# Squares of the last output rows by bank, a merge group in two parts, and stores placed between them

## The chip, the cores and the metric

The kernel runs on one core of one Trainium2 chip. The metric is the device time of one execution in microseconds (us). Five engines have queues of their own: PE (matrix products), DVE (vector work), ACT (activations), POOL (general work and software-made DMAs) and SP (DMA issues alone). They meet only through semaphores.

## The reference

An input x of 16 batches of 512 rows and 256 columns passes four blocks, each of which adds to x what it makes of the row-normalised x:

1. an RWKV block (time mixing with a recurrence along the rows, then channel mixing),
2. a mixture of experts: each of the first 1,024 rows (batches 0 and 1) goes to two of eight experts, two products with a GELU between them, and the two results are added with weights,
3. a gated linear recurrence, whose result is multiplied by an output matrix and divided by its root mean square by row,
4. the same mixture of experts again.

What the change touches is the end of blocks 3 and 4:

```
# block 3
out = hs @ W_out.T
rms = rsqrt(mean(out * out, axis=-1, keepdims=True) + 1e-6)
x = x + out * rms * gamma
# block 4, for rows that have experts
x = x + ys[slot0] * weight0 + ys[slot1] * weight1 + bias
```

Only batches 0 and 1 have expert rows. For the other batches block 4 adds the bias alone.

## The kernel before

The work on one batch is cut into steps (norms, transposes, products, recurrences). Each engine runs a list of such steps that is written out by hand, turn by turn (turn_first, turn_0 to turn_16), so that the steps of several batches and the tiles of the experts lie between each other. An engine takes its list strictly in order. A step first waits on semaphores of the steps that it needs. `Steps` counts them: `steps(name, names, runs)` is one semaphore with a place for each named event of each run, and `await_step` waits for such an event.

`ORDER` is the order in which batches go through block 3; p counts along it. Batches 0 and 1 are at p = 5 and 6, so that their second mixture of experts can be worked off (tiles 20 to 39) while the batches 7 to 15 still pass blocks 1 and 3. The last batch, p = 15, ends when the last expert tile is already done.

The end of the lists is what the change is about.

- PE, `rec_products(p)`: the output product of block 3. A batch has 512 rows, so four row chunks of 128; `rows` makes 2 matmul calls for each of them into `rows_t` and attaches its mark to the last call. `rows_t` is two PSUM banks, row chunks 0 and 1 in the first, 2 and 3 in the second.
- ACT, `sums_of_squares(p)`: waits for that mark (`rproj`), then squares the four row chunks one after the other and sums each row (`ssq`).
- DVE, `mean_square(p)`: the mean of the squares (`msq`). For p = 15 ACT then makes the inverse root by two small steps, Ln and Exp (`last_pow`).
- DVE, `finish(p)`: scales `rows_t` by the inverse root and gamma into `fo`. `residual(p)` adds it to the batch's rows, for p = 14 and 15 on DVE.
- POOL, `picking(1, 0)` and `picking(1, 1)`: 16 indirect DMAs (gathers), two for each of the eight row chunks of batches 0 and 1, that fetch the experts' results into `picked`, in the order of the row chunks.
- DVE, `merge(f, b)`: for the four row chunks of batch b, waits for the chunk's two gathers and adds the two results with their weights to the rows `xf`, so two instructions for a chunk. `merge(1, 0)` stands ahead of `mean_square(15)`, `merge(1, 1)` is the last step of DVE's list.
- POOL, `merge_bias(f, b)`: adds the bias to the rows of batch b by an accumulating DMA, in turns 11 and 12.
- SP, `store(p)`: stores a batch's rows, 512 KB; and, after all turns, four stores of two row chunks each (256 KB) for batches 0 and 1, each behind its merges. The kernel ends when SP has seen all stores land.

Of the kernel before, what the change touches and what calls it, by code (L numbers as in the profile page):

```python
# [11 lines left out]
B, T, D = 16, 512, 256  # L12
P = 128
DC = D // P
TC = T // P
# [3 lines left out]
NB = 2  # L19
# [80 lines left out]
def await_step(eng, steps, run, name):  # L100

    if run < 0:
        return
    eng.wait_ge(steps.sem, steps.count(min(run, steps.runs - 1), name))
# [13 lines left out]
def numbered(name, n):  # L118
    return [f"{name}{k}" for k in range(n)]
# [21 lines left out]
def set_of(p):  # L141
    return int(p in SECOND_SET)
# [6 lines left out]
def hybrid_kernel(nc, x, vecs, bias_row, gamma_row, w_key, w_value, w_recept, w_output, f_w_key, f_w_recept,  # L149
                  f_w_value, w_r_t, w_i_t, w_out_t, expert_weights, expert_indices, w1, w2, out):  # L150
    ctx = ExitStack()
    with ctx:
# [6 lines left out]
        def steps(name, names, runs):  # L159
            return Steps(sem(name), names, runs)  # L160
# [21 lines left out]
        gwo = sb("gwo", [P, DC, D])  # L182
# [62 lines left out]
        rec_sets = [recurrence_set(space, cv_parts1), recurrence_set(timely, cv_parts2)]  # L245
# [52 lines left out]
        rows_t = psum[:, 0:2, :].rearrange("p a (b n) -> p (a b) n", n=D)  # L298
# [25 lines left out]
        out_stored = [sem(f"out_stored{n}") for n in range(3)]  # L324
# [65 lines left out]
        squares = steps("squares", numbered("q", DC), len(SQUARES))  # L390
        rec_om = steps("rec_om", ["om"], B)
        rec = steps("rec", ["h0", "h1"], B)
        rproj = steps("rproj", ["o"], B)
        sumsq = steps("sumsq", numbered("s", TC), B)
        fin = steps("fin", ["ms"] + numbered("f", TC), B)
        fin_pow = steps("fin_pow", ["p"], B - 1)
# [40 lines left out]
        def rows_of(b):  # L437
            return xf[:, TC * b:TC * (b + 1), :] if b < NB else rows_ring[:, (b - NB) % NX]
# [5 lines left out]
        def without_experts(p):  # L444

            return sum(b >= NB for b in ORDER[:p + 1]) - 1
# [17 lines left out]
        def _(sp):  # L464
# [82 lines left out]
            def store(p):  # L547
                if p < B - 2:
                    sp.wait_ge(res.sem, res.count(p, "o"))
                else:  # L550
                    sp.wait_ge(res_last.sem, res_last.count(0, f"o{p}"))
                sp.dma_start(out[ORDER[p]].rearrange("(c p) d -> p c d", p=P), rows_of(ORDER[p]))\
                    .then_inc(out_stored[without_experts(p) % 3], 16)

            def turn_first():
                pass
# [155 lines left out]
            def turn_16():  # L712
                load_first(38)
                load_first(39)
                load_second(39)
                store(12)
                store(13)
                store(14)
                store(15)

            turn_first()
            turn_0()
# [13 lines left out]
            turn_14()  # L736
            turn_15()
            turn_16()
            for b in range(NB):
                for c in range(0, TC, 2):  # L740
                    await_step(sp, merged, 1, f"q{TC * b + c + 1}")
                    sp.dma_start(out[b, c * P:(c + 2) * P].rearrange("(c p) d -> p c d", p=P), rows_of(b)[:, c:c + 2])\
                        .then_inc(out_stored[(B - NB + b) % 3], 16)
            for n in range(3):
                halves = sum((B - NB + b) % 3 == n for b in range(NB))
                sp.wait_ge(out_stored[n], 16 * (len(range(n, B, 3)) + halves))
# [2 lines left out]
        def _(pool):  # L749
# [110 lines left out]
            def merge_bias(f, b):  # L860
                pool.wait_ge(experts_hat.sem, experts_hat.count(f, f"h{NCH - 1}"))
                if (f, b) == (0, 0):
                    pool.wait_ge(bias_spread, TC * 16)
                pool.dma_start(rows_of(b).rearrange("p c d -> p (c d)"), bias_rows, accum_op=ALU.add).then_inc(biased.sem, 16)
# [222 lines left out]
            def turn_11():  # L1087
                norm_power(1)
                keep2(10)
                keep1(11)  # L1090
                scaled_input(7)
                gather(NT)
                merge_bias(1, 1)
                norm1(12)
                mean_power(7)
                gather(NT + 1)
                norm3(8)
                residual(7)
                next_gather(11, 'b')
                next_gather(11, 'c')  # L1100
                keep2(11)
                norm3(9)
                norm2(11)
                scaled_input(8)
                mean_power(8)

            def turn_12():
                keep1(12)
                combine(10)
                keep3(8)  # L1110
                residual(8)
                next_gather(11, 'd')
                next_gather(12, 'b')
                norm1(13)
                norm3(10)
                keep3(10)
                merge_bias(1, 0)
                keep3(9)
                scaled_input(9)
                norm2(12)  # L1120
                next_gather(12, 'c')
                next_gather(12, 'd')
                mean_power(9)
                residual(9)
# [82 lines left out]
        def _(act):  # L1207
# [148 lines left out]
                nc.scalar.activation(s.om[:], s.om[:], ACT.Exp, scale=0.5).then_inc(root.sem, 1)  # L1356

            def sums_of_squares(p):
                act.wait_ge(rproj.sem, rproj.count(p, "o"))
                await_step(act, fin, p - 1, "ms")  # L1360
                for c in range(TC):
                    if c:
                        act.wait_ge(sumsq.sem, sumsq.count(p, f"s{c - 1}"))
                    nc.scalar.activation(square[:], rows_t[:, c, :], ACT.Square, accum_out=ssq[:, c:c + 1])\
                        .then_inc(sumsq.sem, 1)
# [921 lines left out]
        def _(pe):  # L2287
# [20 lines left out]
            def rows(dst, src, w, chunks, st, tokens=range(TC)):  # L2308
                for k in tokens:
                    for c in range(chunks):  # L2310
                        last = nc.tensor.matmul(dst[:, k, :], src[:, c, k * P:(k + 1) * P], w[:, c, :],  # L2311
                                                start=c == 0, stop=c == chunks - 1)
                last.then_inc(st.sem, 1)
# [105 lines left out]

            def rec_products(p):  # L2420
                pe.wait_ge(rec.sem, rec.count(p, "h1"))
                rows(rows_t, rec_sets[set_of(p)].hs, gwo, DC, rproj)

            def tile_in(n):
                pe.wait_ge(gathered[n % 2], 16 * (n // 2 + 1))
# [854 lines left out]
        def _(dve):  # L3280
# [291 lines left out]
            def mean_square(p):  # L3572
                dve.wait_ge(sumsq.sem, sumsq.count(p, f"s{TC - 1}"))
                nc.vector.tensor_scalar(msq[:], ssq[:], 1.0 / D, EPS_RMS, ALU.mult, ALU.add).then_inc(fin.sem, 1)

            def finish(p):
                s = rec_sets[set_of(p)]
                if p < B - 1:
                    dve.wait_ge(fin_pow.sem, fin_pow.count(p, "p"))
                else:  # L3580
                    dve.wait_ge(last_pow.sem, last_pow.count(0, "p"))
                dve.wait_ge(rproj.sem, rproj.count(p, "o"))
                for c in range(TC):
                    nc.vector.scalar_tensor_tensor(s.fo[:, c, :], rows_t[:, c, :], rms[:, c:c + 1], gamma[:],
                                                   ALU.mult, ALU.mult).then_inc(fin.sem, 1)
# [77 lines left out]
                    nc.vector.tensor_scalar(xfn[:, c, :], xf[:, c, :], negmean[3][:, c:c + 1], rstd[3][:, c:c + 1],  # L3663
                                            ALU.add, ALU.mult).then_inc(experts_hat.sem, 1)

            def merge(f, b):
                for c in range(TC * b, TC * (b + 1)):
                    dve.wait_ge(picks[c], 16 * TOPK * (f + 1))
                    await_step(dve, biased, f, f"b{b}")
                    for k in range(TOPK):  # L3670
                        if k:
                            await_step(dve, merged, f, f"p{c}")
                        nc.vector.scalar_tensor_tensor(xf[:, c, :], picked[:, c, k, :], choice_w[:, c, k:k + 1], xf[:, c, :],
                                                       ALU.mult, ALU.add).then_inc(merged.sem, 1)
# [609 lines left out]
            def turn_16():  # L4284
                recur(13)
                second_differences(15)
                channel_mix_key(15)
                channel_mix_high(15)
                channel_mix_low(15)
                channel_mix_receptance(15)  # L4290
                gated_values(14)
                third_stats(14)
                mean_square(13)
                dve.wait_ge(mixture.sem, mixture.count(B - 1, 'out'))
                nc.vector.memset(rec_sets[1].xc[:, :, 0:3], 0.0).then_inc(cols_made, 1)
                finish(13)
                taps(14)
                split_taps(14)
                scales(14)
                gated_input(14)  # L4300
                scaled_input(14)
                recur(14)
                gated_values(15)
                combine_last()
                third_stats(15)
                mean_square(14)
                finish(14)
                residual(14)
                taps(15)
                split_taps(15)  # L4310
                scales(15)
                gated_input(15)
                scaled_input(15)
                recur(15)
                merge(1, 0)
                mean_square(15)
                finish(15)
                residual(15)
                merge(1, 1)

            turn_first()
            turn_0()
# [51 lines left out]
```

## Time and profile before

| what | value |
|---|---|
| time, median of 3 runs | 1249.63 us (1249.07 to 1250.15) |
| profiled execution, time | 1251.48 us |
| its span, first to last instruction | 1249.6 us |
| granted TensorE clock, mean | 0.977 |
| PE busy | 1164.1 us (93%) |
| DVE busy | 901.8 us (72%) |
| ACT busy | 778.0 us (62%) |
| POOL busy | 567.9 us (45%) |
| HBM read, written | 140.16 MB, 16.27 MB |

The profile is of one execution, recorded by the chip's profiler. Its span begins with the first instruction, and all times of rows are counted from there; the execution's own time is 1.9 us longer. Register, branch, semaphore and DMA-issuing instructions are not counted as busy. The granted clock is given as a share of TensorE's higher level (2.4 GHz); 0.50 is its lower level, 1.2 GHz.

### The profile page before, as it was taken

The page shows a single profiled execution, that of the slowest core. Times are in us where ns is not written, and L with a number is a line of the kernel's source. Part 1 is how long each engine was busy: PE and PEld are TensorE (multiplying, and loading weights), DVE is VectorE, ACT ScalarE, POOL GpSimd, SP SyncE. Part 2 cuts the span into 40 slices and gives each one's busy share as a digit, 9 for nine tenths or more (in the row PEclk, how much of TensorE's full clock was granted, in tenths as well). Part 3 has the DMA queues.
Part 4 walks back from the last instruction along what each step waited for, and adds up shares of the span by engine and source line. Part 5 has one row for each costly group of instructions (what it writes and reads, how often), then busy time and mean ns, then how long its engine had stood idle before and what let it go on. Part 6 is the DMA issues. An engine that isn't in the chain of part 4 may idle for free. (4 is left out here: it accounts for less than half of the span.)

```text
span 1249.6 us, 17613 instructions
## 1 busy us (share of the span) xinstructions
PE 1164.1 (93%) x5992; PEld 962.9 (77%) x5992; DVE 901.8 (72%) x1539; ACT 778.0 (62%) x1170; POOL 567.9 (45%) x533
## 2 busy tenths in 40 slices
PE   5399999999999999999988998999999999999982
PEld 2278888888787878878877877878878878788871
DVE  7899987668745776775989887779767836474344
ACT  3565664666645757566567877567677646583633
POOL 6256733535253152652687626528263632334024
PEclk9699999999999999999999998999999999999996
DMA  8002256736667485566342134677555675745643
GB/s 224 17 18 51 35 171 170 208 105 170 191 168 221 128 200 171 162 178 191 92 98 61 34 82 113 188 203 200 141 142 162 181 201 167 193 154 148 182 147 114
DMA packets 115624, 180.64 MB, mean 145 GB/s; under 512 B 10312, under 2 KB 86736, under 8 KB 115536
## 3 DMA queue, kind: packets, MB, share of 16 engines
q1 hardware_dynamic: 94720, 124.46, 30.7%
q0 software_dynamic: 15056, 49.83, 20.6%
q10 hardware_dynamic: 5760, 5.25, 1.2%
q8 instruction: 48, 0.79, 0.3%
q14 instruction: 40, 0.33, 0.1%
HBM read 140.16 MB, written 16.27 MB: 125 GB/s over the span
## 5 line engine op out<-in xcount | busy, mean ns | idle before, releaser
L2400 PE MATMUL psum<-fwv,hid 128*128 128x256 f32 x1024 | 238.9, 382 | 0.1
L2400 PEld LDWEIGHTS psum<-fwv,hid 128*128 128x128 f32 x1024 | 191.6, 191 | 29.1 <-issue 2.7
L803 POOL TENSOR_TENSOR rstd<-varis,half_neg 128x4 f32<-128x4 f32 x64 | 93.0, 1453 | 248.6 <-DVE varis L3322 197.2
L2441 PEld LDWEIGHTS psum<-xst,ew 128*128 128x128 f32 x1024 | 123.3, 192 | 6.4 <-ACT xst L1371 1.6
L2441 PE MATMUL psum<-xst,ew 128*128 128x128 f32 x1024 | 125.4, 276 | 1.2 <-ACT xst L1371 0.6
L2449 PE MATMUL psum<-ew,hidt 128*128 128x256 f32 x512 | 116.3, 380 | 1.6 <-ACT hidt L1384 1.3
L807 POOL TENSOR_SCALAR xhat<-rows_ring,negmean,rstd 128x256 f32<-128x256 f32 x104 | 104.4, 1013 | 15.0 <-PE psum L2293 8.7
L2449 PEld LDWEIGHTS psum<-ew,hidt 128*128 128x128 f32 x512 | 96.3, 190 | 16.2 <-ACT hidt L1384 2.5
L1384 ACT ACTIVATE hidt<-psum 128x512 f32<-128x512 f32 x80 | 47.8, 597 | 96.0 <-PE psum L2441 84.8
L927 POOL DMA_INDIRECT xs<-xf_rows,token_of_slot x40 | 50.9, 1272 | 118.2 <-PE psum L2429 103.1
L1286 ACT ACTIVATE hid<-psum 128x512 f32<-128x512 f32 x128 | 74.8, 593 | 47.0 <-PE psum L2304 33.9
L2304 PE MATMUL psum<-halves,kw_hi 128*128 128x512 f32 x360 | 102.9, 408 | 0.4 <-ACT timely L1259 0.3
L2304 PE MATMUL psum<-xfk_hi,fwk_hi 128*128 128x512 f32 x256 | 90.2, 434 | 6.2 <-ACT hid L1286 6.0
L3541 DVE SCALAR_TENSOR_TENSOR space<-space,vec 128x512 f32<-128x512 f32 x90 | 63.2, 771 | 35.4 <-ACT space L1307 35.4
L2304 PE MATMUL psum<-xfk_hi,fwk_lo 128*128 128x512 f32 x256 | 81.4, 399 | 0.0
L2304 PE MATMUL psum<-parts,fwk_hi 128*128 128x512 f32 x256 | 80.8, 397 | 0.0
L1290 ACT ACTIVATE hid<-hid 128x512 f32<-128x512 f32 x128 | 77.6, 627 | 3.0 <-ACT ys L1392 2.0
L2304 PEld LDWEIGHTS psum<-halves,kw_hi 128*128 128x128 f32 x360 | 67.0, 190 | 16.1 <-issue 0.8
L2293 PE MATMUL psum<-ident,xhat 128*128 128x128 f32 x360 | 48.8, 280 | 28.6 <-DVE xhat L3514 19.8
L2304 PE MATMUL psum<-parts,gw_hi 128*128 128x512 f32 x256 | 70.8, 398 | 3.5 <-DVE parts L3343 2.2
L2311 PE MATMUL psum<-gwo,space 128*128 128x256 f32 x240 | 57.4, 394 | 17.2 <-DVE space L3569 17.2
L2311 PE MATMUL psum<-wo,dec 128*128 128x256 f32 x256 | 60.8, 392 | 9.3 <-DVE dec L3486 9.1
(340 smaller groups left out, 2581.9 us busy)
## 6 DMA issues: line engine op xcount, KB each, us to landing
ew<-in_w SPq DMA_DIRECT2D x64, 1024.0 KB, 6.0
ew<-in_w SPq DMA_DIRECT2D x64, 512.0 KB, 5.1
rows_ring<-bias_rows POOLq DMA_DIRECT2D x28, 512.0 KB, 5.7
rows_ring<-in_x SPq DMA_DIRECT2D x14, 512.0 KB, 6.4
rows_ring<-y POOLq DMA_DIRECT2D x14, 512.0 KB, 5.5
out<-rows_ring SPq DMA_DIRECT2D x14, 512.0 KB, 6.7
rows_ring<-sf POOLq DMA_DIRECT2D x13, 512.0 KB, 4.6
rows_ring<-space POOLq DMA_DIRECT2D x12, 512.0 KB, 5.1
```

The source lines that it names most:

```text
L803: pool.tensor_tensor(dst, src, half_neg[:, 0:src.shape[1]], ALU.pow).then_inc(done, 1)
L807: pool.tensor_scalar(dst[:, c, :], src[:, c, :], negmean[n][:, c:c + 1], rstd[n][:, col0 + c:col0 + c + 1], ALU.add, ALU.mult).then_inc(st ...
L927: pool.indirect_dma_start(out=xs[n % 2][:], out_offset=None, in_=xf_rows, in_offset=bass.IndirectOffsetOnAxis(ap=token_of_slot[:, t:t + 1] ...
L1286: nc.scalar.activation(hid[:, j % NHID, :], ring[f"f{j}"], ACT.Relu).then_inc(relu.sem, 1)
L1290: nc.scalar.activation(hid[:, j % NHID, :], hid[:, j % NHID, :], ACT.Square).then_inc(sq.sem, 1)
L2293: last = nc.tensor.transpose(bank_t[:, c, k * P:(k + 1) * P], src[:, k, c * P:(c + 1) * P], ident[:])
L2304: last = nc.tensor.matmul(dst, w[a][:, c, m * P:(m + 1) * P], src[b][:, c, :], start=n == 0, stop=n == len(terms) - 1)
L2311: last = nc.tensor.matmul(dst[:, k, :], src[:, c, k * P:(k + 1) * P], w[:, c, :], start=c == 0, stop=c == chunks - 1)
L2400: last = nc.tensor.matmul(rows4[:, k, :], hid[:, j % NHID, k * P:(k + 1) * P], fwv[:, j, :], start=j == 0 and k % 2 == 0, stop=j == FC - 1 ...
L2441: last = nc.tensor.matmul(bank_e[:, j * P:(j + 1) * P], ew1[:, c, at:at + P], xst[:, c, :], start=c == 0, stop=c == DC - 1)
L2449: last = nc.tensor.matmul(bank_e[:, 0:D], hidt[:, j, :], ew2[:, j, :], start=j == 0, stop=j == FC - 1)
L3541: nc.vector.scalar_tensor_tensor(s.cv[:, c, :], s.xc[:, c, j:j + T], col(f"conv{j}", c), s.cv[:, c, :], ALU.mult, ALU.add).then_inc(conv.s ...
```

## The change

Five edits, all at the end of the lists.

1. The output product of the last batch is made in two calls of `rows`, one for each PSUM bank, each with a mark of its own (`rproj_last`, o0 and o1). ACT waits for o0 before squares 0 and 1 and for o1 before squares 2 and 3; `finish(15)` waits for o1.
2. `merge` can do a part of its row chunks. Row chunks 0 and 1 of batch 1 are merged right behind `merge(1, 0)`, ahead of `mean_square(15)`; chunks 2 and 3 stay at the end.
3. The stores of the merged rows are no longer behind all turns of SP's list. Three of the four half stores stand ahead of the last batch's store, the fourth behind it.
4. `merge_bias(1, 0)` and `merge_bias(1, 1)` change places on POOL.
5. `rproj` loses its last run to `rproj_last`.

```diff
--- before.py
+++ after.py
@@ -390,7 +390,8 @@
         squares = steps("squares", numbered("q", DC), len(SQUARES))
         rec_om = steps("rec_om", ["om"], B)
         rec = steps("rec", ["h0", "h1"], B)
-        rproj = steps("rproj", ["o"], B)
+        rproj = steps("rproj", ["o"], B - 1)
+        rproj_last = steps("rproj_last", numbered("o", TC // 2), 1)
         sumsq = steps("sumsq", numbered("s", TC), B)
         fin = steps("fin", ["ms"] + numbered("f", TC), B)
         fin_pow = steps("fin_pow", ["p"], B - 1)
@@ -552,6 +553,11 @@
                 sp.dma_start(out[ORDER[p]].rearrange("(c p) d -> p c d", p=P), rows_of(ORDER[p]))\
                     .then_inc(out_stored[without_experts(p) % 3], 16)
 
+            def store_merged(b, c):
+                await_step(sp, merged, 1, f"q{TC * b + c + 1}")
+                sp.dma_start(out[b, c * P:(c + 2) * P].rearrange("(c p) d -> p c d", p=P), rows_of(b)[:, c:c + 2])\
+                    .then_inc(out_stored[(B - NB + b) % 3], 16)
+
             def turn_first():
                 pass
 
@@ -716,7 +722,11 @@
                 store(12)
                 store(13)
                 store(14)
+                store_merged(0, 0)
+                store_merged(0, 2)
+                store_merged(1, 0)
                 store(15)
+                store_merged(1, 2)
 
             turn_first()
             turn_0()
@@ -736,11 +746,6 @@
             turn_14()
             turn_15()
             turn_16()
-            for b in range(NB):
-                for c in range(0, TC, 2):
-                    await_step(sp, merged, 1, f"q{TC * b + c + 1}")
-                    sp.dma_start(out[b, c * P:(c + 2) * P].rearrange("(c p) d -> p c d", p=P), rows_of(b)[:, c:c + 2])\
-                        .then_inc(out_stored[(B - NB + b) % 3], 16)
             for n in range(3):
                 halves = sum((B - NB + b) % 3 == n for b in range(NB))
                 sp.wait_ge(out_stored[n], 16 * (len(range(n, B, 3)) + halves))
@@ -1090,7 +1095,7 @@
                 keep1(11)
                 scaled_input(7)
                 gather(NT)
-                merge_bias(1, 1)
+                merge_bias(1, 0)
                 norm1(12)
                 mean_power(7)
                 gather(NT + 1)
@@ -1114,7 +1119,7 @@
                 norm1(13)
                 norm3(10)
                 keep3(10)
-                merge_bias(1, 0)
+                merge_bias(1, 1)
                 keep3(9)
                 scaled_input(9)
                 norm2(12)
@@ -1356,9 +1361,12 @@
                 nc.scalar.activation(s.om[:], s.om[:], ACT.Exp, scale=0.5).then_inc(root.sem, 1)
 
             def sums_of_squares(p):
-                act.wait_ge(rproj.sem, rproj.count(p, "o"))
+                if p < B - 1:
+                    act.wait_ge(rproj.sem, rproj.count(p, "o"))
                 await_step(act, fin, p - 1, "ms")
                 for c in range(TC):
+                    if p == B - 1:
+                        act.wait_ge(rproj_last.sem, rproj_last.count(0, f"o{c // 2}"))
                     if c:
                         act.wait_ge(sumsq.sem, sumsq.count(p, f"s{c - 1}"))
                     nc.scalar.activation(square[:], rows_t[:, c, :], ACT.Square, accum_out=ssq[:, c:c + 1])\
@@ -2419,7 +2427,11 @@
 
             def rec_products(p):
                 pe.wait_ge(rec.sem, rec.count(p, "h1"))
-                rows(rows_t, rec_sets[set_of(p)].hs, gwo, DC, rproj)
+                if p < B - 1:
+                    rows(rows_t, rec_sets[set_of(p)].hs, gwo, DC, rproj)
+                else:
+                    for k in range(0, TC, 2):
+                        rows(rows_t, rec_sets[set_of(p)].hs, gwo, DC, rproj_last, (k, k + 1))
 
             def tile_in(n):
                 pe.wait_ge(gathered[n % 2], 16 * (n // 2 + 1))
@@ -3579,7 +3591,10 @@
                     dve.wait_ge(fin_pow.sem, fin_pow.count(p, "p"))
                 else:
                     dve.wait_ge(last_pow.sem, last_pow.count(0, "p"))
-                dve.wait_ge(rproj.sem, rproj.count(p, "o"))
+                if p < B - 1:
+                    dve.wait_ge(rproj.sem, rproj.count(p, "o"))
+                else:
+                    dve.wait_ge(rproj_last.sem, rproj_last.count(0, f"o{TC // 2 - 1}"))
                 for c in range(TC):
                     nc.vector.scalar_tensor_tensor(s.fo[:, c, :], rows_t[:, c, :], rms[:, c:c + 1], gamma[:],
                                                    ALU.mult, ALU.mult).then_inc(fin.sem, 1)
@@ -3663,8 +3678,8 @@
                     nc.vector.tensor_scalar(xfn[:, c, :], xf[:, c, :], negmean[3][:, c:c + 1], rstd[3][:, c:c + 1],
                                             ALU.add, ALU.mult).then_inc(experts_hat.sem, 1)
 
-            def merge(f, b):
-                for c in range(TC * b, TC * (b + 1)):
+            def merge(f, b, part=range(TC)):
+                for c in (TC * b + k for k in part):
                     dve.wait_ge(picks[c], 16 * TOPK * (f + 1))
                     await_step(dve, biased, f, f"b{b}")
                     for k in range(TOPK):
@@ -4313,10 +4328,11 @@
                 scaled_input(15)
                 recur(15)
                 merge(1, 0)
+                merge(1, 1, range(2))
                 mean_square(15)
                 finish(15)
                 residual(15)
-                merge(1, 1)
+                merge(1, 1, range(2, TC))
 
             turn_first()
             turn_0()
```

## Rows read from the trace of the kernel before

**Rows 1.** Chain that ended last, final links: start us, length us, engine, line.

```profile
1231.38 6.16 PE psum L2311 x16
1240.66 1.27 DVE space L3584 x3
```

**Rows 2.** Windows: busy of PE, PEld, DVE, ACT, POOL; granted clock, DMA share, GB/s.

```profile
1231.00:1234.00 3.00, 2.62 (x6) 2.19 (x7) 2.89 (x8) 0.00 (x0) 2.21 (x3) 0.50 0.31 87
1234.00:1238.00 4.00, 3.52 (x11) 2.52 (x9) 0.87 (x2) 0.44 (x2) 2.70 (x3) 0.71 0.35 98
...
1243.00:1249.60 6.60, 0.00 (x0) 0.00 (x0) 3.71 (x9) 0.00 (x0) 0.00 (x0) 0.50 0.71 238
```

**Rows 3.** Timeline of all engines: start us, length us, engine, line, [idle before it <- releaser].

```profile
1231.15 3.76 DVE L3673 SCALAR_TENSOR_TENSOR xf<-ew,choice_w,xf 128x256 f32<-128x256 f32 x8
1231.18 0.94 POOL L936 DMA_INDIRECT ew<-ys_rows,slot_i  x1 [0.31 <-issue]
...
1231.38 6.14 PE L2311 MATMUL psum<-gwo,space 128*128 128x256 f32 x16 [11.72 <-DVE space L3569]
...
1236.36 0.95 POOL L936 DMA_INDIRECT ew<-ys_rows,slot_i  x1 [0.30 <-issue]
1237.56 0.38 ACT L1364 ACTIVATE square<-psum 128x256 f32<-128x256 f32 x1 [10.03 <-PE psum L2311]
1237.84 0.19 ACT L1364 ACTIVATION_READ_ACCUMULATOR square<-psum 128x1 f32 x1
1238.06 0.38 ACT L1364 ACTIVATE square<-psum 128x256 f32<-128x256 f32 x1
...
1239.58 0.17 DVE L3574 TENSOR_SCALAR msq<-ssq 128x4 f32<-128x4 f32 x1 [4.68 <-ACT square L1364]
1239.79 0.20 ACT L2263 ACTIVATE rms<-msq 128x4 f32<-128x4 f32 x1 [0.24 <-DVE msq L3574]
1240.02 0.20 ACT L2265 ACTIVATE rms<-rms 128x4 f32<-128x4 f32 x1
1240.26 1.66 DVE L3584 SCALAR_TENSOR_TENSOR space<-psum,rms,gamma 128x256 f32<-128x256 f32 x4 [0.51 <-ACT rms L2265]
1241.95 1.23 DVE L3695 TENSOR_TENSOR rows_ring<-rows_ring,space 128x1024 f32<-128x1024 f32 x1
1243.10 3.75 DVE L3673 SCALAR_TENSOR_TENSOR xf<-ew,choice_w,xf 128x256 f32<-128x256 f32 x8
```

**Rows 4.** Timeline of PE alone, cut off at 1234.9.

```profile
1231.38 3.75 PE L2311 MATMUL psum<-gwo,space 128*128 128x256 f32 x8 [11.72 <-DVE space L3569]
```

**Rows 5.** Windows of half a microsecond, columns as in group 2.

```profile
1236.00:1236.50 0.50, 0.50 (x3) 0.38 (x3) 0.00 (x0) 0.00 (x0) 0.20 (x2) 0.66 0.06 16
1236.50:1237.00 0.50, 0.50 (x4) 0.45 (x3) 0.00 (x0) 0.00 (x0) 0.50 (x1) 1.00 0.65 131
```

**Rows 6.** Timeline of SP: its issue of two stores.

```profile
1243.21 0.37 SPq L552 DMA_DIRECT2D out<-rows_ring  x1
...
1246.88 0.37 SPq L742 DMA_DIRECT2D out<-xf  x1
```

**Rows 7.** DMA issues of those two: KB, us from issue to landing.

```profile
out<-rows_ring SPq DMA_DIRECT2D x1, 512.0 KB, 2.9
out<-xf SPq DMA_DIRECT2D x1, 256.0 KB, 2.3
```

**Rows 8.** DMA traffic: 1243.6 to 1249 in 40 slices; mean from 1244.5 to 1246.

```profile
GB/s 0 0 0 46 296 357 341 357 326 341 303 364 387 341 326 334 288 372 379 341 342 319 303 372 364 357 326 334 357 296 364 364 334 326 364 334 364 266 69 0
...
DMA packets 516, 0.51 MB, mean 341 GB/s; under 512 B 16, under 2 KB 516, under 8 KB 516
```

**Rows 9.** Gathers' times to landing: of results from 1215 us; of all tiles' inputs.

```profile
DMA to landing us min/median/max: 2.6/2.8/3.7
...
DMA to landing us min/median/max: 2.7/5.4/8.8
```

**Rows 10.** Source lines: the bias additions by DMA, duration ns, first and last start.

```profile
L864 POOL DMA_DIRECT2D xf<-bias_rows x4: 995/1144/1277, 227.3 to 864.9; - x4
```

## The prediction, on record before the changed kernel was run

> **What bounds the kernel now.** I read the page first, for the busy shares, then the chain that ended last, because an edit of the last 50 us of a 1250 us program can only matter where that chain runs through it. Its last links [rows 1] are what the reader should see: PE's output products of the last batch, then, 3.1 us behind their end, DVE's scaling of them. Over the whole span PE carries the chain, but in this tail PE, ACT, DVE and SP hand one batch to each other, and each waits. The windows say the same by stage [rows 2]: from 1231 to 1238 PE works, from 1243 to the end no engine but DVE, and the DMA queues move 238 GB/s, which is the output leaving.
>
> The timeline then gives every link [rows 3]. PE makes the output products from 1231.38 to 1237.52. ACT starts the first of four squares at 1237.56, 0.04 us after PE's end, because it waits for one mark that stands behind all products; the last sum must be out by 1239.58, when DVE makes the mean. That mean, ACT's two small steps (1239.79 and 1240.02), DVE's scaling (1240.26, 1.66 us) and residual (1241.95, 1.23 us) follow each other with gaps of 0.03 to 0.04 us. Then DVE runs eight merges of the second group of expert rows, 1243.10 to 1246.85, and the last store leaves SP at 1246.88 [rows 6]. It lands 2.3 us after its issue [rows 7], at 1249.18, and the span ends 0.4 us later. Everything from 1231.38 to the end is thus one chain. Beside it DVE is idle for 4.68 us ahead of the mean [rows 3], and SP stores nothing in that time.
>
> **Part 1, squares bank by bank.** The products fill two PSUM banks, eight matmul records each; the edit gives each bank its own mark. The first eight records take 3.75 us [rows 4], over half of the 6.14, since the granted clock is 0.50 up to 1236, 0.66 as a mean to 1236.5 and 1.00 behind that [rows 2, 5]. The first mark would stand at 1235.13. One square with its accumulator read takes (1239.58 − 1237.56) / 4 = 0.50 us, so squares 0 and 1 run from about 1235.2 to 1236.2, beside PE's second half. That work hides them with 1.3 us to spare; without that cover they cost their 1.0 us again. Squares 2 and 3 start at 1237.56 as before and end at 1238.55. Removed from the chain: 2 x 0.50 = 1.0 us. Added: two waits on ACT that are already satisfied (squares 1 and 3), and two real ones. Behind ACT's real wait stand only the last squares and the two small steps; nobody else waits for ACT. The trace shows no price for a satisfied wait of just this kind. From above it is bounded by the gap between a square's accumulator read (1237.84, 0.19 us) and the next square (1238.06), which holds one such wait already: 0.03 us; from below by nothing. I take nothing and keep 0.1 us for all of them in the range. PE gets a mark on the eighth record and no wait.
>
> **Part 2, half of the second merge group goes ahead of the mean.** Eight merges take 3.75 us, 0.47 each [rows 3]. Four of them (row chunks 4 and 5) move behind the first group, which ends at 1231.15 + 3.76 = 1234.91; they would run to 1236.8, inside DVE's idle stretch. Part 1 shortens that stretch: the mean can now start at 1238.58. Spare: 1.8 us. The moved merges wait for the gathers of chunk 5, of which the last is issued at 1231.18 [rows 3]; a gather lands 2.6 to 3.7 us after its issue [rows 9], so at 1234.9 at the latest, when DVE has just finished the first group. No wait. Removed from the chain: 4 x 0.47 = 1.88 us. Without the cover (mean held back) each microsecond past 1238.58 costs one.
>
> Of the chain after it: residual and scaling start 1.0 us earlier, the four remaining merges start at 1242.10 and end at 1242.10 + 1.87 = 1243.97, against 1246.85. They need the gathers of chunks 6 and 7, the last issued at 1236.36 [rows 3] and landed by about 1239.1 to 1240.1; first need is 1242.10.
>
> **Part 3, stores as rows stand.** Before, all four half stores and that of the last batch leave after 1243.21, and the DMA engines run without a pause from 1244.0 to 1248.7 at 341 GB/s [rows 8]: 1.57 MB, 4.6 us. After, three half stores leave at about 1233.1, 1235.0 and 1236.9, as their rows are merged. In that time the gathers leave two thirds of the DMA engines' time free (share 0.31 and 0.35 [rows 2]). The three carry 0.79 MB, 2.3 us at 341 GB/s. Were the last gather held back by all of it, it would land at 1239.1 + 2.3 = 1241.4, before its need at 1242.10. Nothing, then. On SP the store of the last batch now stands behind the wait for chunk 5's merge; that is met at 1236.8, and the issue takes 0.37 us; the last batch's rows stand only at 1242.2. Nothing either.
>
> What is left at the end: 512 KB issued at 1242.2, then 256 KB at 1244.0. In the trace of before the 512 KB took 2.9 us from issue to landing with idle engines ahead of it [rows 7], of which 0.524 MB / 341 GB/s = 1.54 us are transfer; 1.36 are fixed. For 256 KB that makes 1.36 + 0.77 = 2.1 us, if the 512 KB are out of the way by then: 1242.2 + 2.4 = 1244.6, and the 256 KB begin to move no sooner than about 1244.9. So the last store lands at 1246.1, 2.1 instead of 2.3 us after its issue: 0.2 us. The bounds are 2.1 and 2.9 us; I take 2.1, whose base row is the same queue's store on idle engines.
>
> The Trainium skill, DMA: Bandwidth & Descriptors, section "Anatomy of one DMA — SWDGE (gpsimd) path", puts a transfer at 2.0 us fixed, most of it the receipt of the write, plus its bytes over 436 GB/s. By that the last store would take about 2.6 us (an estimate from the page), and the gain of the whole change would be 2.6 us. It was fitted on the other kind of queue, and the row of before, 2.3 us with a queue ahead of it [rows 7], lies under it, so the row decides.
>
> **Part 4, the two bias additions change places on POOL.** Same kind, same size, 1.0 to 1.3 us of issue; the later one is issued at 864.9 [rows 10], and its rows are wanted at 1231. Nothing, in either direction.
>
> **The sum.** 1.00 + 1.88 + 0.2 = 3.1 us. The profiled execution took 1251.48 us with a span of 1249.6, so 1.9 us lie around it; by this sum it would be 1248.4 with a span of 1246.5. The median of the runs, 1249.63, lies 1.85 us lower, and what is cut is the same: 1246.5 us, 0.25% less. About 0.2% (2.5 us) is what a measurement of this kernel can tell from no change, so the forecast stands only 0.6 us beyond that line.
>
> **Rivals.** First, the last store does not get shorter. It is a write to memory just behind another, and may take up to the 2.9 us of the nearest whole store [rows 7]. For it: 512 KB go out on the same queue 1.8 us ahead of it. Against: by 1244.9 they should be gone. Gain 1.00 + 1.88 − 0.6 = 2.3 us, 1247.3: within 0.2%. The page named above belongs here, with its 2.6 us.
> Second, the split squares save nothing. The first bank's squares run late, because the first mark comes with the second, or ACT reads one bank slowly while PE writes the other. For it: no row of this tail shows ACT squaring beside PE. Against: ACT begins 0.04 us after its mark [rows 3]. Gain 1.88 + 0.2 = 2.1, time 1247.5: within 0.2%.
> Third, the early stores hold back the last gathers. The gathers of the tiles' inputs, all through the program, land in 5.4 us as a median and 8.8 at worst [rows 9]; at 8.8 the last would land at 1245.2 and the last two merges wait 2.1 us for it. Gain 1.0, time 1248.6. Against: the bound of part 3, by which it lands at 1241.4; at the median of 5.4 us it lands at 1241.8, still early.
> Fourth, the mean is held behind the moved merges, and the kernel is slower. DVE works in order; the mean, and after it ACT's root, DVE's scaling and the last batch's store, stand behind the wait for chunk 5. It costs from a landing at 1237.6 on, eats the gain at 1240.7, and is 0.2% slower from 1243.2, which is 12 us after the issue at 1231.18. At 13 us it lands at 1244.2, 6.6 us past 1237.6: 1249.6 − 3.1 + 6.6 = 1253.1. Against: the longest gather of the program is 8.8, and these are issued before the first early store leaves.
>
> **Chances.** The forecast (gain 2.6 to 3.5) 0.62; longer last store 0.14, of which a third still passes the line; split saves nothing 0.10; late gathers 0.06; slower 0.03; the rest, 0.05, is shifts of a microsecond elsewhere in the program, half of them to either side of the line. Faster by over 0.2%: 0.62 + 0.05 + 0.02 = 0.69, slower 0.03, the same 0.28. The range must hold the forecast with its bounds (0.2 us of landing, 0.1 of waits, 0.5 us for medians that scatter by 1.1 us over three runs) and the two nearest rivals at 1247.3 and 1247.5: 1245.5 to 1248.0.
>
> **What the profile after would show.** ACT's squares in two pairs, about 1235.2 and 1237.56; DVE's first merge row with twelve in a row up to about 1236.8, a single idle of 1.8 us ahead of the mean at 1238.6; four merges at the end, from 1242.1 to 1244.0; SP's half stores at 1233.1, 1235.0, 1236.9 and 1244.0; the span's end at 1246.5. The prediction is wrong if the mean starts after 1238.8 (then the gathers of chunk 5, or the first mark, were late), if DVE pauses inside the last four merges (early stores against gathers), or if the last store takes over 2.5 us to land.

## The result, and the profile after

The changed kernel took 1247.14 us as the median of 19 runs (1245.25 to 1256.13), the kernel before, in as many runs beside it, 1251.32 us. The ratio is 0.9969 with a 95% interval of 0.9958 to 0.998: 0.31% faster, 2.5 to 5.3 us. The prediction was 1246.5 us and 3.1 us, or 0.25%. Single executions scatter by several us, so the tail of the trace says more of the change than two medians do.

The timeline of all engines in the changed kernel, as in [rows 3] (start us, length us, engine, line):

```profile
1229.91 5.56 DVE L3688 SCALAR_TENSOR_TENSOR xf<-ew,choice_w,xf 128x256 f32<-128x256 f32 x12
...
1230.13 5.99 PE L2319 MATMUL psum<-gwo,space 128*128 128x256 f32 x16 [11.92 <-DVE space L3581]
...
1231.83 4.04 SPq L558 DMA_DIRECT2D out<-xf  x3
...
1233.98 0.38 ACT L1372 ACTIVATE square<-psum 128x256 f32<-128x256 f32 x1 [7.83 <-PE psum L2319]
...
1234.55 0.38 ACT L1372 ACTIVATE square<-psum 128x256 f32<-128x256 f32 x1
...
1236.16 0.38 ACT L1372 ACTIVATE square<-psum 128x256 f32<-128x256 f32 x1 [1.13 <-PE psum L2319]
...
1236.72 0.38 ACT L1372 ACTIVATE square<-psum 128x256 f32<-128x256 f32 x1
...
1237.23 0.17 DVE L3586 TENSOR_SCALAR msq<-ssq 128x4 f32<-128x4 f32 x1 [1.76 <-ACT square L1372]
...
1237.91 1.66 DVE L3599 SCALAR_TENSOR_TENSOR space<-psum,rms,gamma 128x256 f32<-128x256 f32 x4 [0.51 <-ACT rms L2273]
1239.61 1.22 DVE L3710 TENSOR_TENSOR rows_ring<-rows_ring,space 128x1024 f32<-128x1024 f32 x1
1240.75 1.91 DVE L3688 SCALAR_TENSOR_TENSOR xf<-ew,choice_w,xf 128x256 f32<-128x256 f32 x4
1240.86 0.37 SPq L553 DMA_DIRECT2D out<-rows_ring  x1
1242.69 0.37 SPq L558 DMA_DIRECT2D out<-xf  x1
```

The products start at 1230.13 instead of 1231.38, and the span ends at 1245.2 instead of 1249.6. All else is to be read from the products' start: the tail from there to the span's end was 18.22 us and is 15.11. Of these 3.11 us, 0.15 are the output products themselves, which took 6.14 us and take 5.99. What the reader sees is the forecast's picture: squares in two pairs, the first of them beside PE; twelve merges in a row, then DVE idle for 1.76 us (1.8 was forecast); four merges at the end; three half stores early and one late.

The windows of the same stages as in [rows 2], moved by 1.25 us:

```profile
1229.75:1232.75 3.00, 2.62 (x6) 2.19 (x7) 2.89 (x8) 0.00 (x0) 2.33 (x2) 0.50 0.29 89
1232.75:1236.75 4.00, 3.37 (x11) 2.43 (x9) 2.61 (x6) 1.45 (x7) 2.14 (x2) 0.75 0.74 210
1241.75:1245.20 3.45, 0.00 (x0) 0.00 (x0) 0.88 (x2) 0.00 (x0) 0.00 (x0) 0.50 0.67 228
```

In the second stage DVE's busy time rises from 0.87 to 2.61 us, ACT's from 0.44 to 1.45, and the DMA engines' share from 0.35 to 0.74: work of the end now lies beside the products. The last stage is 3.45 us long where it was 6.60.

The DMA traffic of the changed kernel from 1240.5 to 1245 in 40 slices, and its issues (KB, us to landing), as in [rows 7, 8]:

```profile
GB/s 0 0 0 0 0 0 0 0 0 0 0 182 364 328 373 337 328 355 355 364 328 337 364 346 264 37 0 137 346 355 328 364 355 319 128 0 0 0 0 0
...
out<-rows_ring SPq DMA_DIRECT2D x1, 512.0 KB, 2.9
out<-xf SPq DMA_DIRECT2D x1, 256.0 KB, 2.1
```

Two blocks with a hole between them: the last half store finds the engines free and lands after 2.1 us.

The other 1.25 us of the profiles' difference are not the change's. One POOL power near the program's start, first in the trace of before, then after:

```profile
54.32 2.97 POOL L803 TENSOR_TENSOR rstd<-varis,half_neg 128x4 f32<-128x4 f32 x1 [21.08 <-DVE varis L3322]
```

```profile
53.06 2.97 POOL L808 TENSOR_TENSOR rstd<-varis,half_neg 128x4 f32<-128x4 f32 x1 [20.78 <-DVE varis L3334]
```

The offset of 1.26 us stands at 54 us, where nothing is changed yet, and is still 1.25 us where the products start. In the other runs' traces the same instruction lies from 1.33 us earlier to 0.98 us later than in that of before.

### The profile page after: what moved, and what is told of

The parts are those of the page before. It is cut to its first block and busy times, and to the rows that moved or that the text cites. A ratio compares the mean times of both kernels' runs of the same rounds, so it can differ in the third digit from the quotient of the medians.

```text
span 1245.2 us, 17616 instructions
## 1 busy us (share of the span) xinstructions
PE 1163.0 (93%) x5992; PEld 962.5 (77%) x5992; DVE 902.7 (72%) x1539; ACT 777.9 (62%) x1170; POOL 567.0 (46%) x533
## 5 line engine op out<-in xcount | busy, mean ns | idle before, releaser
L2319 PEld LDWEIGHTS psum<-gwo,space 128*128 128x128 f32 x240 | 47.5, 202 | 28.5 <-issue 20.7
```

## The experiments

Each trace is read by three numbers: the length of the last 16 output matmuls, the tail from their start to the span's end, and the difference of the two. The difference is needed because the products' length changes by itself: where PE was left idle ahead of them it was 5.95 to 6.75 us, by when the granted clock rose. The span's end is taken from the trace to a hundredth of a microsecond, since the views show it to a tenth.

| kernel | span's end us | products us | tail us | tail less products us | ratio to before, 95% interval |
|---|---|---|---|---|---|
| before | 1249.60 | 6.14 | 18.22 | 12.08 | |
| the change | 1245.24 | 5.99 | 15.11 | 9.12 | 0.9969 (0.9958 to 0.998) |
| squares alone | 1252.34 | 6.75 | 17.88 | 11.13 | 0.9986 (0.9972 to 0.9999) |
| merges alone | 1252.38 | 5.95 | 18.09 | 12.14 | 0.9992 (0.9979 to 1.0005) |
| stores alone | 1252.25 | 6.55 | 18.51 | 11.96 | 0.9992 (0.9981 to 1.0004) |
| squares and merges, late stores | 1248.03 | 6.00 | 17.11 | 11.11 | 0.9995 (0.9982 to 1.0008) |
| three chunks early | 1243.64 | 6.10 | 14.91 | 8.81 | 0.9977 (0.9959 to 0.9995) |
| fewer waits | 1248.84 | 6.24 | 15.29 | 9.05 | one run |
| more stores | 1248.07 | 6.69 | 16.03 | 9.34 | one run |
| busy PE | 1244.63 | 3.69 | 13.38 | 9.69 | 0.9956 (0.9942 to 0.997) |
| halves | 1246.80 | 3.69 | 13.46 | 9.77 | 0.9962 (0.9947 to 0.9977) |
| before with busy PE | 1246.34 | 3.69 | 15.76 | 12.07 | one run |

The first four columns are of one execution each. The runs' times bear them out only where the difference is large: the intervals of the change and of the late stores don't overlap. Differences of a few tenths of a microsecond stand on the traces alone.

**Which part gives what.** Two theories: each term of the sum counts by itself; or the 1.57 MB of stores that leave behind the last batch set the end as well (the drain). Four kernels keep parts of the change.

Squares alone (stores and merges as before):

```diff
-                merge(1, 1, range(2))
...
-                merge(1, 1, range(2, TC))
+                merge(1, 1)
...
+                store(15)
                 store_merged(0, 0)
                 store_merged(0, 2)
                 store_merged(1, 0)
-                store(15)
```

> Of the change only the two marks of the last output products are kept; merges and stores stand as before. All runs of this set are read by their tail, from the first matmul of the last batch's output products to the end of the span: 18.2 us before the change, 15.1 after it. Both theories expect the squares to come in pairs and take 0.9 us off: a tail of 17.3 us. If the split saved nothing, 18.2.

The tail less the products fell by 0.95 us. The tail itself reads 17.88, since this run's products took 6.75 us. Its products and its mean:

```profile
1234.46 6.75 PE L2319 MATMUL psum<-gwo,space 128*128 128x256 f32 x16 [11.86 <-DVE space L3581]
...
1242.33 0.17 DVE L3586 TENSOR_SCALAR msq<-ssq 128x4 f32<-128x4 f32 x1 [4.36 <-ACT square L1372]
```

The mean comes 1.12 us behind the products' end, before the change 2.06.

Merges alone (late stores as above, and ACT waits for the second mark at once):

```diff
-                    if p == B - 1:
-                        act.wait_ge(rproj_last.sem, rproj_last.count(0, f"o{c // 2}"))
+                    if p == B - 1 and c == 0:
+                        act.wait_ge(rproj_last.sem, rproj_last.count(0, f"o{TC // 2 - 1}"))
```

> Only the early half of the second merge group is kept; all squares wait for the second mark, and the last batch's store and the four half stores leave at the end. Theory of the sum (the last merges set the end, each term counts by itself): 1.9 us less, a tail of 16.3. Rival theory, the drain (the end is set by 1.57 MB that leave after the last batch's rows stand, 4.6 us at 341 GB/s): nothing gained, 18.1 to 18.2.

18.09: nothing gained, as the drain says; the sum is off by 1.8 us. Its DMA traffic from 1245.5 to 1252:

```profile
GB/s 0 0 0 0 0 0 0 0 82 315 372 334 347 353 315 365 359 322 328 334 391 328 328 290 384 365 334 309 321 372 372 315 353 347 353 353 290 51 0 0
```

The last merge ended at 1247.81, and the DMA engines are busy without a hole for nearly four microseconds longer.

Stores alone (merges and squares as before):

```diff
                 store_merged(0, 0)
                 store_merged(0, 2)
-                store_merged(1, 0)
                 store(15)
+                store_merged(1, 0)
                 store_merged(1, 2)
```

> Only the early stores are kept, and of them the two of batch 0, whose rows are merged early in the kernel of before too; squares and merges as before. The last merges still end 15.5 us into the tail. Both theories: 0.2 us less by a last store that lands sooner, 18.0. If early stores hold back the last gathers, DVE pauses in the last merges and the tail is over 18.2.

11.96 against 12.08 from the products' end. The tail is over 18.2, but by products of 6.55 us and not by a pause of DVE, whose eight last merges took 3.75 us as before:

```profile
1245.93 3.75 DVE L3688 SCALAR_TENSOR_TENSOR xf<-ew,choice_w,xf 128x256 f32<-128x256 f32 x8
```

So the stores alone give 0.1 us, the merges alone nothing.

Squares and merges with late stores (the store lines of the first experiment alone):

> Squares and merges as in the change, but all stores of merged rows behind the last batch's store. Theory of the sum: only the 0.2 us of the last landing are lost, a tail of 15.3 us. The drain: the last batch's rows stand 0.9 us sooner than before and 4.6 us of stores follow, so 17.3, and the early merges gain nothing without the early stores.

17.11, or 11.11 from the products' end where squares alone have 11.13: the squares' 1.0 us and no more. The DMA traffic of this kernel from 1241 to 1247, and its issues:

```profile
GB/s 0 0 0 0 0 0 0 0 0 0 116 355 341 355 348 335 294 375 375 335 335 294 355 375 362 335 294 355 355 355 321 328 335 382 341 342 342 348 328 375
...
out<-xf SPq DMA_DIRECT2D x4, 256.0 KB, 3.3
```

From 1242.5 on there is no hole: the last merge ended at 1243.48, but its rows wait behind some 1.0 MB (1.57 less their own 0.26, less 1.0 us at 341 GB/s). Between this kernel and the change, only the stores' place differs, and it is worth 2.0 us.

**How far the drain reaches.** One more row chunk ahead of the mean:

```diff
-                merge(1, 1, range(2))
+                merge(1, 1, range(3))
...
-                merge(1, 1, range(2, TC))
+                merge(1, 1, range(3, TC))
```

> The change, with one more row chunk (6) merged ahead of the mean, so that two merges are left behind the residual instead of four. Read from the end of the last output products to the end of the span, where the kernel of before has 12.1 us and the change 9.1. Theory of the sum: the last rows stand 0.95 us sooner, 8.1 us, if the gathers of chunk 6 land by 5 us into the tail. The drain: the last batch's 512 KB leave first and take 1.54 us, the last half store starts to move only behind them: 8.8. If the gathers of chunk 6 are late, DVE's mean is late and the tail is 9.1 or more.

8.81, as the drain has it (8.8), where the sum has 8.1. Its timeline (two rows), then its DMA traffic from 1239 to 1244 with issues:

```profile
1234.50 1.01 DVE L3688 SCALAR_TENSOR_TENSOR xf<-ew,choice_w,xf 128x256 f32<-128x256 f32 x2 [0.41 <-DMA ew<-ys_rows,slot_i]
...
1240.48 0.37 SPq L558 DMA_DIRECT2D out<-xf  x1
```

```profile
GB/s 0 0 0 0 0 0 0 0 0 0 0 57 319 344 319 369 352 328 344 287 393 377 352 328 336 328 360 344 344 336 74 0 0 0 0 0 0 0 0 0
...
out<-xf SPq DMA_DIRECT2D x1, 256.0 KB, 2.8
```

The hole between the last two stores is closed, and the last one lands 2.8 us after its issue instead of 2.1. The chunk's gathers were 0.41 us late for DVE, but not for the mean.

**The waits on ACT.**

```diff
-                    if p == B - 1:
+                    if p == B - 1 and c % 2 == 0:
```

> The change without the two waits of ACT that are already satisfied (squares 1 and 3). If such a wait has the price of the gap (0.06 us, 0.57 instead of 0.51 from square to square), squares come 0.51 us apart and the tail from the products' end is 9.0 instead of 9.1; if the longer gap comes from squaring beside PE, the second pair is 0.57 apart still.

Timeline of ACT, second pair of squares:

```profile
1239.82 0.38 ACT L1372 ACTIVATE square<-psum 128x256 f32<-128x256 f32 x1 [1.45 <-PE psum L2319]
...
1240.33 0.38 ACT L1372 ACTIVATE square<-psum 128x256 f32<-128x256 f32 x1
```

0.51 us apart in both pairs, where the change has 0.56 and 0.57. A satisfied wait on ACT costs about 0.06 us here, and one of the two lies on the chain: 9.05 instead of 9.12.

**Whether early stores hold back gathers.** Six more stores of 256 KB into spare memory, two behind each early one:

```diff
+                for n, (b, c) in enumerate(((0, 0), (0, 2), (1, 0))):
+                    store_merged(b, c)
+                    for k in range(2):
+                        sp.dma_start(spare[2 * n + k], rows_of(b)[:, c:c + 2]).then_inc(spare_stored, 16)
```

> The change, with each of the three early half stores followed by two more of the same size into spare memory: 2.36 MB, 6.9 us at 341 GB/s, beside the last gathers. The four last gathers landed 2.2 to 3.6 us after their issue in the change. Rival of late gathers: they land after 5 to 9 us, DVE pauses ahead of the last merges, the tail is over 9.1 us from the products' end. Otherwise they land later but before the residual is done, 10.6 us into the tail, and the tail stays at 9.1.

Of the last gathers' times the trace of the change and that of this kernel show these (min, median, max us; of the change the last two gathers, of this kernel the last three that the trace holds; the very last is missing in it):

```profile
DMA to landing us min/median/max: 3.2/3.4/3.6
```

```profile
DMA to landing us min/median/max: 2.9/3.7/4.2
```

They land up to 4.2 us after their issue, where the last four of the change took 3.1 to 3.6 us (not 2.2 to 3.6, as the expectation has it). DVE made its last four merges right behind the residual, without a pause, and the last store was issued 6.57 us behind the products' end, as in the change. Three times the early bytes cost DVE nothing. The tail less the products is 0.2 us longer than the change's, and that lies behind the landing of the last store: 0.6 us from there to the span's end instead of 0.4. SP has one more wait there, for the spare stores; that it is the reason isn't shown.

**The clock of the last products.** PE is idle for 11.9 us ahead of them. Here it is kept at work:

```diff
                 gate_products(15, [(relu, 15, f'f{j}') for j in (7, 5, 6)])
+                pe.wait_ge(y_out, 2 * NT)
+                for k in range(24):
+                    nc.tensor.matmul(bank_e[:, 0:D], gwo[:, 0, 0:P], gwo[:, 1, :], start=True, stop=True)
```

> The change, with 24 more matmul calls of 256 columns on PE between the last gate products and the last output products, in 11.9 us in which PE is idle; their result is not used. The output products ran at a granted clock of 0.50 for most of their 6.0 us after that idle time. If idle time ahead of them is why the clock is low, it stays at 1.00, the products take 3.5 us, the mean then waits for the moved merges (5.4 us into the tail instead of 7.1), and the tail is 13.3 us instead of 15.1. If the clock falls all the same: no gain.

Two windows of this kernel, columns as in [rows 2], the first in what was PE's idle time, the second over the output products:

```profile
1225.00:1226.00 1.00, 1.00 (x6) 0.90 (x5) 1.00 (x2) 0.75 (x1) 1.00 (x1) 1.00 0.47 131
...
1232.00:1235.00 3.00, 2.94 (x14) 2.25 (x12) 2.89 (x8) 0.98 (x5) 2.09 (x3) 1.00 0.45 127
```

Its timeline, the output products and the mean:

```profile
1231.25 3.69 PE L2319 MATMUL psum<-gwo,space 128*128 128x256 f32 x16 [1.38 <-DVE space L3584]
...
1236.53 0.16 DVE L3589 TENSOR_SCALAR msq<-ssq 128x4 f32<-128x4 f32 x1
```

The granted clock is 1.00 throughout (0.50 and 0.75 in the windows of the change), the products take 3.69 us, and the mean now follows the moved merges without idle time: DVE is the bound, which is why 2.3 us of the products give 1.7 of the tail. A tail of 13.38 us is the shortest of all.

The same lines in the kernel of before:

> The kernel of before with nothing but the 24 extra matmul calls. If the clock's gain has nothing to do with the change, the products take 3.7 us instead of 6.1 and all that follows, the 4.6 us of stores too, moves 2.45 us ahead: a tail of 15.8 us instead of 18.2, nearly what the whole change gives. If it needs the change's free DVE, less.

15.76, so the clock's gain needs nothing of the change:

```profile
1230.58 3.69 PE L2311 MATMUL psum<-gwo,space 128*128 128x256 f32 x16 [1.49 <-DVE space L3572]
```

**A version of all that.** On top of the busy PE and the fewer waits: the last batch in halves, its parts and single row chunks stored as they stand.

```diff
                 mean_square(15)
+                merge(1, 1, range(2, 3))
-                finish(15)
-                residual(15)
-                merge(1, 1, range(2, TC))
+                finish(15, range(2))
+                residual_half(15, 0)
+                finish(15, range(2, TC))
+                residual_half(15, 2)
+                merge(1, 1, range(3, TC))
...
-                store(15)
-                store_merged(1, 2)
+                store_merged(1, 2, 1)
+                store_half(15, 0)
+                store_half(15, 2)
+                store_merged(1, 3, 1)
```

> What the runs so far point to: the busy PE, one wait fewer on ACT's squares, chunk 6 merged in DVE's gap behind the mean, the last batch scaled, added and stored in two halves, and the last two row chunks stored by themselves, so that 128 KB are left for the end. With the products at full clock DVE works almost without a gap. The drain and DVE's list together: last merge 10.2 us into the tail, last store free to move at 11.1, a tail of 12.4 us (18.2 before, 15.1 with the change, 13.35 with the busy PE alone). If the halves only add issues and waits, 13.3. If the gathers of chunk 6 land later than 5.4 us into the tail, as much longer as they are late.

13.46: a miss, no better than the busy PE alone. Its timeline (three rows), then POOL's last gather and the DRAIN that ends POOL's list (duration in ns, start):

```profile
1239.35 1.01 DVE L3698 SCALAR_TENSOR_TENSOR xf<-ew,choice_w,xf 128x256 f32<-128x256 f32 x2 [0.56 <-DMA ew<-ys_rows,slot_i]
...
1243.30 1.00 DVE L3698 SCALAR_TENSOR_TENSOR xf<-ew,choice_w,xf 128x256 f32<-128x256 f32 x2
1244.33 0.34 SPq L563 DMA_DIRECT2D out<-xf  x1
```

```profile
1238.39 1.13 POOL L948 DMA_INDIRECT ew<-ys_rows,slot_i  x1 [0.30 <-issue]
...
L152 POOLq DRAIN  x1: 21825/21825/21825, 1224.8 to 1224.8; - x1
```

DVE, now the bound, waited 0.56 us for chunk 6's gathers, with the scaling queued behind. The last merge ended 10.96 us into the tail, not 10.2. The 128 KB then landed 1.7 us after the issue, as 1.36 us fixed and 0.38 of transfer would have it, but the span ended 0.8 us behind that, where the change has 0.4. The rows of POOL say why: its DRAIN lasts until 1246.6, half a microsecond past the landing at 1246.0, and the engines' last semaphores follow right behind it. In every trace here it ends 7.9 to 8.2 us after the issue of the last gather; in the change that is 1242.3, well before the last store lands at 1244.8. So with a tail this short, POOL's gathers are a third limit of the end. The later merge (0.76 us) and this (some 0.35) make up the 1.1 us of the miss. That is read from the order of the records; no run moved the gathers.

## Why the prediction was right

The total held: 3.1 us were forecast, the traces' tails show 3.11 (2.96 without the shorter products), and the interval of the runs, 2.5 to 5.3 us, holds them. That 1247.14 us lies in the stated range is partly luck, though. The forecast of 1246.5 us starts from a median of three runs, 1249.63 us, where nineteen gave 1251.32; from there the same sum gives 1248.2, above the range of 1245.5 to 1248.0. The medians of nineteen differ by 4.2 us, about 1 us more than the tails, which the interval allows; no run shows where it would come from. By its steps:

- Squares by bank, 1.0 us: 0.95 alone, two squares of 0.50 less one wait. The price of a satisfied wait was taken as nothing with 0.03 us as its upper bound; it is 0.06. The gap in [rows 3] held one wait already and so showed the sum of gap and wait, not what a second one adds.
- Merges ahead of the mean, 1.88 us, and stores as rows stand, 0.2 us: the sum is right (2.0 us where 2.1 were forecast), the split is not. This is the step that was mis-sized. The prediction found the drain of 4.6 us in [rows 8] and then charged the stores only with the landing of the last one. In the kernel of before two limits tie: the last merged rows leave at 1246.88 and land at 1249.18, and a drain that begins at 1244.0 ends at 1248.7 and lands at about the same time. Taking 1.88 us from the one alone gives nothing (merges alone), easing the other alone gives 0.1 (stores alone), and the stores' place is worth 2.0 us once the merges are early. The terms could be added only because the change makes both.
- The 2.1 us of the last landing: measured 2.1. By the estimate from the Trainium skill, DMA: Bandwidth & Descriptors, section "Anatomy of one DMA — SWDGE (gpsimd) path", it would have been 2.6; the measurement decides.
- Bias additions in another order: nothing to be seen; the two traces are 1.26 us apart at 54 us and 1.25 us at the start of the products.

Of the rivals, the longer last store did not come here, but does when the merges come 0.95 us sooner (2.8 us). The split squares do save their time beside PE. The gathers do land later, the last two after 3.2 to 3.6 us (2.7 to 2.8 before), by 1237.9, but their rows are merged from 1240.75 on. The mean was not held: it came 1.11 us behind the products' end, as two squares and the wait make it.

## What to carry to other kernels

Where two limits end together, a chain of instructions and a queue of transfers, the gain of an edit to one of them isn't its own length; work out each end separately, and move both or neither. At a program's end, count the bytes that can only leave after the last wait: at 341 GB/s each 256 KB was 0.77 us here. And look at the granted clock of a short burst on the chain that follows idle time: keeping PE at work took 1.7 to 2.5 us off the tail, where the whole change took 3.0.

## What the runs showed of the hardware

Not expected: 11.7 to 11.9 us without matmuls put the granted clock at 0.50, and it rose only well into the next burst, at a different point in each run, so that the same 16 matmuls took 5.95 to 6.75 us; at 1.00 they took 3.69. A satisfied wait on ACT cost 0.06 us. POOL's DRAIN at the end took until 7.9 to 8.2 us after the issue of its last gather. And the program's first 54 us alone differ by up to 2.3 us between the traces, from 1.33 us earlier to 0.98 us later than before; where the last products start, it is 5.7 us (1228.73 to 1234.46), more than the change's size.
